# First triangle layer: the Wo product in two blocks of 64 rows, and the exponentials scaled by ScalarE

## What was changed

In the first layer (`TRANSPOSED`; `W` is `N`, 64):

- `o_sb` has two slots instead of four, with no zeros. ScalarE takes all the sums in one copy of 256 columns instead of two masked ones, and VectorE then overwrites the lower or upper half of the entries by two predicated copies, 128 elements in each partition, straight from PSUM. VectorE waits for ScalarE's copy in between, right after the join, and TensorE's first unit of the next pair waits for the second of them.
- The Wo product is four matmuls with 64 weight columns each, two into PSUM rows 0 to 63 and two into rows 64 to 127, one after the other by turns, instead of four with 128. The rows of Wo and the places of v1 are turned to match; Wo is loaded by 16 transfers instead of 8.
- ScalarE scales the exponentials by 1/sum in eight activations of 64 columns, which VectorE did in one operation of 512.

```diff
@@ load_late_matrices @@
-            sp.dma_start(wo[rows, :, :], wo_rows[g]).then_inc(s["late_weights_in"], 16)
+            if paired:
+                for ii in range(2):
+                    of = wo_rows[g].rearrange("q (c o) n -> q o c n", o=2)[:, i ^ ii]
+                    sp.dma_start(wo[rows, 2 * ii:2 * ii + 2, :], of).then_inc(s["late_weights_in"], 16)
+            else:
+                sp.dma_start(wo[rows, :, :], wo_rows[g]).then_inc(s["late_weights_in"], 16)
@@ TensorE @@
+                        if TRANSPOSED:
+                            for k in range(REGIONS // 2):
+                                for ii in range(2):
+                                    of = slice(N * ii, N * ii + N)
+                                    mm = nc.tensor.matmul(psum[of, Y, 0:E], o_sb[:, k, of], wo[:, 2 * ii + k, :],
+                                                          start=(k == 0), stop=(k == REGIONS // 2 - 1))
+                        else:
                             for k in range(REGIONS):
                                 mm = nc.tensor.matmul(psum[0:t, Y, 0:E], o_of(dense)[:, k, 0:t], wo[:, k, :],
                                                       start=(k == 0), stop=(k == REGIONS - 1))
@@ ScalarE, after the exponentials @@
+                    if prep and TRANSPOSED:
+                        act.wait_ge(s["inv_ready"], after(nxt))
+                        wait_past(act, s["a_mm"], after(nxt - 1))
+                        for c in range(2 * R):
+                            ins = nc.scalar.activation(probs[:, c * N:c * N + N], psum[:, T_BANK, c * N:c * N + N],
+                                                       ACT.Copy, scale=inv[:, c:c + 1])
+                        ins.then_inc(s["probs_ready"], 1)
@@ ScalarE, after the join @@
+                        if TRANSPOSED:
+                            nc.scalar.activation(o_sb.rearrange("p c (o j) -> p (c o) j", o=2), sums_of[:, :, 0, :], ACT.Copy
+                                                 ).then_inc(s["o_taken"], 1)
+                        else:
                             for ii, first, columns, to in o_places(n):
                                 ins = nc.scalar.activation(to, sums_of[:, :, 0, first:first + columns],
                                                            ACT.Copy, scale=row_mask[:, ii:ii + 1])
                             ins.then_inc(s["o_copy"], 1)
@@ put_v1 @@
+                            turn = (1 - 2 * ii) * 16 if TRANSPOSED else 0
-                                         [list(first.ap[0]), [32 * 32, 2], [4 * 32 + 2, 8], [32, 4]])
+                                         [list(first.ap[0]), [32 * 32 + turn, 2], [4 * 32 + 2, 8], [32, 4]])
@@ VectorE @@
+                        if TRANSPOSED:
+                            wait_past(dve, s["probs_ready"], after(nxt - 1))
                         nc.vector.reciprocal(inv, sums[nxt % 2]).then_inc(s["inv_ready"], 1)
+                    if prep and not TRANSPOSED:
                         dve.wait_ge(s["inv_ready"], after(nxt))
                         wait_past(dve, s["a_mm"], after(nxt - 1))
                         nc.vector.tensor_tensor(probs.rearrange("p (c l) -> p c l", c=2 * R),
...
@@ join_sums @@
+                    if TRANSPOSED:
+                        dve.wait_ge(s["o_taken"], after(n))
+                        sums_by = psum[:, OW, :].rearrange("p (c o e j) -> p c o e j", c=REGIONS // 2, o=2, e=2)
+                        upper = row_mask[:, 1:2].bitcast(I32).unsqueeze(2).to_broadcast([P, REGIONS // 2, N])
+                        for ii in range(2):
+                            ins = nc.vector.copy_predicated(o_sb[:, :, N * ii:N * ii + N], upper, sums_by[:, :, 1 - ii, 0, :])
+                        ins.then_inc(s["o_copy"], 1)
```

More of the change, by code:

```diff
@@ L124 @@
             "probs_ready", "a_mm", "a_copy", "d_ready", "p_ready", "unit_mm",
-            "sums_joined", "o_copy", "wo_mm", "h0_ready", "stats1", "mean1", "stats2",
+            "sums_joined", "o_taken", "o_copy", "wo_mm", "h0_ready", "stats1", "mean1", "stats2",
             "mean2", "log", "near", "rstd", "hn_ready", "hT_mm", "hT_copy", "w1_mm",
@@ L135, in load_early_matrices, with load_late_matrices @@
         sp.dma_start(dst[:, :], src.rearrange("(a n) -> a n", a=1).to_broadcast([P, E])).then_inc(s["weights_in"], 16)
-def load_late_matrices(sp, w, s, w2, wo):
+def load_late_matrices(sp, w, s, w2, wo, paired=False):
     sp.dma_start(w2[:, :, :], w["W2"].rearrange("(k p) n -> p k n", p=P)).then_inc(s["late_weights_in"], 16)
@@ L209, in triangle_layer @@
             s[k] for k in ("weights_in", "late_weights_in", "mask_made", "b1_mm", "b1_made", "b_made"))
-        WEIGHTS, LATE_WEIGHTS = 8, 9
+        WEIGHTS, LATE_WEIGHTS = 8, 17 if TRANSPOSED else 9
         def load_weights(sp):
@@ L274, in triangle_layer @@
         result = source["result"]
-        o_sb = part(REGIONS * P).rearrange("p (k n) -> p k n", k=REGIONS)
+        K_SLOTS = REGIONS // 2 if TRANSPOSED else REGIONS
+        o_sb = part(K_SLOTS * P).rearrange("p (k n) -> p k n", k=K_SLOTS)
         if not TRANSPOSED:
@@ L383, in _ @@
                 if TRANSPOSED:
-                    load_late_matrices(sp, w, s, w2, wo)
+                    load_late_matrices(sp, w, s, w2, wo, paired=True)
                 for n in range(-2, PAIRS):
@@ L452, in body @@
                         wait_past(pe, s["hT_copy"], after(dense - 1))
-                        for k in range(REGIONS):
-                            mm = nc.tensor.matmul(psum[0:t, Y, 0:E], o_of(dense)[:, k, 0:t], wo[:, k, :],
-                                                  start=(k == 0), stop=(k == REGIONS - 1))
+                        if TRANSPOSED:
[5 more added lines that the diff above has]
+                        else:
+                            for k in range(REGIONS):
+                                mm = nc.tensor.matmul(psum[0:t, Y, 0:E], o_of(dense)[:, k, 0:t], wo[:, k, :],
+                                                      start=(k == 0), stop=(k == REGIONS - 1))
                         mm.then_inc(s["wo_mm"], 1)
@@ L615, in body @@
                         wait_past(act, s["wo_mm"], sum(tile["last_pair"] < n for tile in tiles))
[L616 to L619, removed]
+                        if TRANSPOSED:
+                            nc.scalar.activation(o_sb.rearrange("p c (o j) -> p (c o) j", o=2), sums_of[:, :, 0, :], ACT.Copy
+                                                 ).then_inc(s["o_taken"], 1)
+                        else:
+                            for ii, first, columns, to in o_places(n):
+                                ins = nc.scalar.activation(to, sums_of[:, :, 0, first:first + columns],
+                                                           ACT.Copy, scale=row_mask[:, ii:ii + 1])
+                            ins.then_inc(s["o_copy"], 1)
                     if prep:
```

## What the kernel has to compute

```python
q, k, v1, v2 = (x_in @ W for W in (Wq, Wk, Wv1, Wv2))      # each B, N, N, H, d_k
scores = einsum('bilhd,bljhd->biljh', q, k) / sqrt(d_k)
att = softmax(scores, axis=2)                               # over l
out = einsum('biljh,bilhd,bljhd->bijhd', att, v1, v2)
h = layer_norm(x_in + out.reshape(B, N, N, E) @ Wo)
h = relu(h @ W1 + b1) @ W2 + b2 + h
return layer_norm(h)
```

## Where the time went without the edit

| what | value |
|---|---|
| median of 3 runs | 1687.88 us (1686.11 to 1700.95) |
| the profiled execution's own time | 1689.01 us |
| its span, slowest of 8 cores | 1687.2 us (cores 1675.9 to 1687.2) |
| TensorE busy | 1552.0 us, 92% of the span |
| VectorE busy | 1098.7 us, 65% |
| ScalarE busy | 946.1 us, 56% |
| GpSimd busy | 1021.4 us, 61% |

### Profiler output for the unedited kernel

How to read it: one execution, slowest core, us unless ns; L and a number is a source line. 1 busy time by engine, 2 the same in 40 slices (tenths; PEclk the granted TensorE clock), 3 DMA queues, 4 the chain that set the end, 5 groups by cost and what they waited for, 6 DMA issues and landing times. The chain is left out here.

```text
span 1687.2 us, 54292 instructions; the slowest of 8 cores (1675.9 to 1687.2 us)
## 1 busy us (share of the span) xinstructions
PE 1552.0 (92%) x23121; PEld 1394.2 (83%) x23121; DVE 1098.7 (65%) x1932; ACT 946.1 (56%) x2763; POOL 1021.4 (61%) x738
## 2 busy tenths in 40 slices
PE   5997999999999998689999999999999996789886
PEld 5985878778787877589999999999999995667766
DVE  1457999999999997235555555555554345677764
ACT  1993555555464654344665656665655564566643
POOL 2666899999999997002555555555555530566750
PEclk7998999999999999799999999999999996899997
DMA  6431011101010101330000000000001230000001
GB/s 154 132 97 43 21 25 26 30 22 31 21 31 21 31 22 36 97 102 13 20 8 13 20 20 20 20 20 20 15 14 36 76 90 3 25 20 18 23 11 25
DMA packets 71233, 62.17 MB, mean 37 GB/s; under 512 B 13086, under 2 KB 68062, under 8 KB 70992
## 3 DMA queue, kind: packets, MB, share of 16 engines
q1 hardware_dynamic: 68400, 54.35, 12.0%
q10 hardware_dynamic: 2016, 3.21, 0.5%
q0 software_dynamic: 576, 1.14, 0.2%
HBM read 47.01 MB, written 11.66 MB: 35 GB/s over the span
## 5 line engine op out<-in xcount | busy, mean ns | idle before, releaser
L750 POOL TENSOR_TENSOR tri_work<-tri_v,tri_work 128x1024 f32<-128x1024 f32 (+1 forms) x294 | 571.7, 1974 | 154.8 <-PE tri_psum L423 88.7
L650 DVE TENSOR_TENSOR tri_work<-tri_v,tri_psum 128x1024 f32<-128x1024 f32 (+1 forms) x490 | 491.6, 1036 | 81.5 <-PE tri_psum L423 77.4
L1773 POOL TENSOR_TENSOR global_p_low<-global_ring,global_p_high 128x512 fp32r<-128x512 f32 (+1 forms) x208 | 255.5, 1229 | 264.6 <-ACT global_ring L1656 264.6
L423 PE MATMUL tri_psum<-tri_work,tri_v_diag 128*32 128x128 f32 (+1 forms) x12544 | 364.3, 258 | 40.3 <-POOL tri_work L750 16.8
L423 PEld LDWEIGHTS tri_psum<-tri_work,tri_v_diag 128*32 128x32 f32 x12544 | 278.9, 110 | 116.2 <-DVE tri_work L650 39.8
L1736 DVE TENSOR_TENSOR global_top<-global_psum,global_top 128x512 f32<-128x512 f32 (+1 forms) x195 | 128.9, 661 | 239.3 <-PE global_psum L1597 238.0
L1660 ACT ACTIVATE global_ring<-global_psum 128x512 f32<-128x512 f32 (+1 forms) x208 | 119.4, 574 | 235.0 <-DVE global_top L1736 197.8
L1597 PE MATMUL global_psum<-global_q_high,global_k_high 128*128 128x256 f32 (+1 forms) x832 | 234.9, 282 | 4.3 <-DVE global_q_low L1672 4.3
L1597 PE MATMUL global_psum<-global_q_low,global_k_high 128*128 128x256 f32 (+1 forms) x832 | 232.6, 280 | 0.0
L1597 PE MATMUL global_psum<-global_q_high,global_k_low 128*128 128x256 f32 (+1 forms) x832 | 232.4, 279 | 0.0
L1611 PE MATMUL global_psum<-global_v_parts,global_p_high 128*128 128x258 f32 (+1 forms) x800 | 228.1, 285 | 1.6 <-POOL global_p_low L1773 1.6
(11 more groups left out here) (241 smaller groups left out, 2786.1 us busy)
## 6 DMA issues: line engine op xcount, KB each, us to landing
global_x_first<-in_xq_cols SPq DMA_DIRECT2D x16, 256.0 KB, 3.1
tri_wo<-in_xk_rows SPq DMA_DIRECT2D x16, 256.0 KB, 3.7
tri_w<-in_xk_cols SPq DMA_DIRECT2D x16, 256.0 KB, 4.8
tri_work<-in_xq_rows SPq DMA_DIRECT2D x32, 128.0 KB, 3.3
tri_work<-in_xq SPq DMA_DIRECT2D x64, 64.0 KB
global_projections<-x_centred SPq DMA_DIRECT2D x6, 512.0 KB, 5.5
qT<-global_projections ACTq DMA_DIRECT2D x12, 256.0 KB, 3.8
global_qT<-qT SPq DMA_DIRECT2D x12, 256.0 KB, 2.9
```

Source lines behind the costliest of these rows:

```text
L423: mm = nc.tensor.matmul(to.rearrange("p (e j) -> p e j", e=2)[:, :, 0:W], v1_diag[:, block * 32:block * 32 + 32], two[:, a, g], start=(u = ...
L650: nc.vector.tensor_tensor(prod_d[k % 2][:, 0:CU * W].rearrange("p (d j) -> p d j", d=CU), v2[:, c:c + CU, :], psum[:, A[n % 2], (c // D) * ...
L750: nc.gpsimd.tensor_tensor(prod_p[k % 2][:, 0:CU * W].rearrange("p (d j) -> p d j", d=CU), v2[:, c:c + CU, :], a_sb[n % 2][:, h * N:h * N + ...
L1773: nc.gpsimd.tensor_tensor(low, slot(e), high.bitcast(F32), ALU.subtract).then_inc(s["p_low"], 1)
```

## Forecast, written ahead of the run

TensorE was taken to set the pace of the first triangle layer's pair loop; 1.0 us gained less about 0.7 given back left 0.3 to 0.4 us a pair, times 32 about 11 us: 1677 us, range 1665 to 1690.

## Timing with the edit

The kernel needs nearly the same time, 0.46% less.

The changed kernel takes 1679.44 us (median of 20 runs) against 1686.92 us of the kernel before on the same chips. The ratio, taken without the slow runs, in which the cores of one die or of both ran at a lower granted clock, is 0.9954, 95% interval 0.9939 to 0.9969. That is 7.8 us less, between 5.2 and 10.3; the two medians of 20 lie 7.5 us apart.

A forecast was written before the change was run, and what follows sets the result against it.

The forecast's parts named there:

- the two blocks of rows would run side by side and halve the product: Wo product on TensorE, first triangle layer's pair loop: two 64-row blocks run abreast, 2.0 to 1.0 us in each pair.
- gave back about 0.7 of 1.0 us: Joining of sums: the new hop ends VectorE's second product near 404.2 instead of 403.08, costing TensorE about 0.7 us a pair.
- The difference of gain and loss: Pair loop: the shorter Wo product less the wait for VectorE leaves 0.3 to 0.4 us a pair, times 32.
- The strongest way to a slower kernel: Wo product: blocks don't overlap, TensorE keeps 2.0 us plus 0.7 us wait, 22 us, 1710 us; slower by over 1%: 0.10.
- the scaling moved to ScalarE: Pair loop: VectorE loses the 0.69 us scaling; ScalarE, busy 168 of 300 us, can take it; transposes come later.
- VectorE's total left little room below 15.6 us: Pair loop: VectorE's work and waiting sum to 15.6 us a pair, which with GpSimd's 15.5 leaves little room below.
- the start: Start of the kernel: eight extra small loads of Wo may cost a microsecond.

## Afterwards

### Why the prediction was right in direction and range, and a little high in size

The forecast was 1677 us, 11 us less than before, within 1665 to 1690; measured were 1679.44 us and 7.8 us less (5.2 to 10.3). A pair below is one round of the first layer's loop, from join to join.

- **The main cause: TensorE sets the pace of the pairs, and the Wo product was shortened there, but more than half of the gain came back as a wait for VectorE.** Before, TensorE is busy 294.5 of 300 us. The Wo product, with what it holds up, goes from 1.92 to 1.01 us, 0.91 a pair. With it comes a second hop in the joining of sums: VectorE waits 0.45 us for ScalarE's copy and copies for 0.40 us, so its second product is late and TensorE reaches the Wo product 1.59 us after its first unit, where it was 1.01: 0.58 given back. A pair falls from 16.53 to 16.22 us, the loop by 10.5 us. That the Wo product sets the pace was shown by making it longer: with 1.78 us of further passes a pair took 18.00 us, 1.78 more. That the hop gives gain back was shown by leaving it out, and nothing else: a pair then took 15.85 us, 0.37 less, and the kernel 1664.13 us. Of the 0.91 us 0.68 are there in that kernel; about 0.2 comes back in the four units behind the Wo product, which take 2.10 us in place of 1.89, with a wait for VectorE among them.
- **The forecast said the two blocks of rows would run side by side and halve the product, 2.0 to 1.0 us.** Right: 1.99 to 1.08 us. That it is the overlap and not the narrower matmul was shown by issuing the first block's matmuls three times over: the product then took 2.86 us, 12 passes of 0.22 us in a single block and a short tail. The Trainium skill, TensorEngine Tiling (Array Packing), Tiling Modes, says that "Tiles operate independently" and lists 128 x 64 as a division of the array into two tiles; the trace agrees, with 1.08 us against 1.99.
- **The forecast gave back about 0.7 of 1.0 us.** The mechanism was right, both terms were sized somewhat high: 0.58 of 0.91. VectorE's second product came 0.95 us later behind the join than before (1.28 us against 0.33), where the forecast had it end 1.1 later; the two copies held it up for 0.40 us instead of the estimated 0.50, the wait for ScalarE for 0.45 instead of 0.55. The difference of gain and loss, 0.3 to 0.4 forecast, was 0.31.
- **The strongest way to a slower kernel, that the blocks don't overlap, did not happen**: 1.08 us rule it out.
- **The forecast counted no gain for the scaling moved to ScalarE.** Right. With the two-block product alone and the scaling still on VectorE, a pair took the same 16.22 us and the kernel 1678.92 us, ratio 0.9936 against 0.9954 of the full change, intervals overlapping; with the scaling alone moved a pair took 16.53 us as before. VectorE has the room: with the full change it waits 0.74 us for TensorE at just that place. The forecast's remark that VectorE's total left little room below 15.6 us named no limit that was reached: the pair stood at 16.22 for the late second product.
- **The step that missed is the start.** The forecast allowed a microsecond there, for the extra small loads of Wo, which its sum doesn't hold, and nothing for the scaling. With the two-block product alone, which has those loads, the way from the first reciprocal to the first join was 17.7 us as before. What costs there is the scaling on ScalarE: eight activations (1.75 us) stand ahead of the transposes in place of one VectorE operation (0.69 us), and VectorE waits 3.22 us for the operands of its first product instead of 1.44. With the scaling alone moved the way took 18.7 us, 1.1 more (18.74 against 17.67). The full change showed 19.6 on core 0 and 18.7 to 20.5 over the cores, 1.9 more than before in the median. Of that, 1.1 us is the scaling: the two cores whose granted clock on this way was 0.97 and 0.98 took 18.7. The rest goes with a lower granted clock, 0.91 on core 0 and 0.77 on the core with 20.5 us. The two-block product alone had two such cores as well (0.86 and 0.85, 19.4 and 19.5 us); why the clock was lower there no run tested.
- Loop and start together, -10.5 and about +1.9, give -8.6 us, inside the measured interval. What lies ahead of the first reciprocal is not in this sum: it starts anywhere between 123 and 132 us over the cores of the two traces, and whether the loads cost anything there is not shown.

### What to carry to other kernels

Halving a matmul stage by putting two blocks of output rows side by side works, but price the data layout it asks for as part of the same loop: here a hop from VectorE to ScalarE and back delayed the next product of VectorE by 0.95 us, although TensorE's own release came in time, and that took back more than half of the gain. Work moved off an engine that then only waits at that place buys nothing, and a chain of small operations in place of a large one shows up where the pipeline is still empty (1.1 us here, once).

### What the runs showed of the hardware

- Two blocks of 64 output rows overlap whether their matmuls alternate or come one block after the other: 1.08 and 1.09 us for eight passes. With twelve passes of one block queued ahead of four of the other, the total was 2.86 us, so the second block's passes ran beside the last of the first; strictly one after the other in the queue's order, sixteen passes of 0.215 us would be 3.4 us. The Trainium skill, TensorE: Matmul & The Clock Gate, Part 3: Packing small matmuls, describes matmuls as keeping the order of the queue in start and end. In these runs the total is shorter than that order allows across two blocks, and the measurement decides; the records don't name the block of a pass, so which pass starts when is not shown.
- A second predicated copy of 128 elements per partition behind another costs VectorE 0.20 us (0.50 us for two, with the next product starting 0.40 us after the first began); one copy of 256 columns by ScalarE costs 0.39 us, where the two masked ones of 256 columns each took 0.84.
